# An attention kernel's last three groups in a new written order, with a second home for the context of odd tiles in the last group and the output bias laid into the output banks ahead

### What does this kernel compute?

```python
def _L0_attn_ref(x, ...):            # x is the normed input
    Q = (x @ Wq + bq); K = (x @ Wk + bk); V = (x @ Wv + bv)
    ...
    attn = softmax(Q K^T / sqrt(128) + causal mask)
    ctx = attn V                      # heads side by side, 2048 wide
    y = jax.nn.gelu(ctx @ Wo + bo, approximate=False)
    r = x + y
    return layernorm(r) * gamma + beta

xn = _layernorm(x)
s = _L0_attn_ref(xn, ...)
g = _silu(_L0_ffn_ref(xn, w_gate_up, w_down))
x = x + s * g
```

### What was edited?

The odd tiles of the last group get a context buffer of their own (cT_last), so ch no longer waits for the output product of the tile just before. The low half of tile 0 there is made in two pieces of two heads, and the output product waits for each. When the third row's result has been taken out of the output banks, VectorE copies bo into them, and the last row's products add onto it; the GELU of the last tiles then reads PSUM directly, and the steps ty are gone. Tile 3's low halves in the last group are made by VectorE (pw) instead of GpSimd (pl). One of the four last stores is issued by ScalarE. The lists of the last three groups are rewritten on all engines. In the diff old lines come first; of the lists the ends are shown.

```diff
 TENSOR_TAIL = """
...
-P3.1- S1.1 P3.2- S1.2 S2.0 S1.3 P3.3- S2.3 O0-- P2.0- S0.3 P2.1- P2.2- S0.0 S1.0 O3- S2.2 P1.0- P1.1- O2- T2.0
-T2.1 P0.0- O1- T1.1 T2.2 P3.0 O0- P3.1 P3.2 P3.3 P2.0 P2.1 T1.0 T0.0 P2.2 O3 P1.0 P1.1 O2 P0.0 O1 O0
...
+S2.0 S3.0 S3.1 S1.2 S2.2 S1.3 P3.0- O1-- S2.1 P3.1- S2.3 P3.2- S0.3 S1.0 S1.1 P3.3- S0.0 O0-- P2.0- S0.2 P2.1-
+S0.1 P2.2- O3- P1.0- T2.1 P1.1- O2- P0.0- T2.0 T2.2 T1.0 O1- P3.0 P3.1 P3.2 O0- P3.3 P2.0 P2.1 T1.1 P2.2 T0.0 O3
+P1.0 P1.1 O2 P0.0 O1 O0
 SCALAR_TAIL = """
...
-ph3.2- e3.0 e3.1 ph3.3- ch0-- ph2.0- e2.1 ph2.1- ph2.2- e1.3 e0.1 e1.1 ch3- e2.0 ph1.0- ph1.1- e1.2 ph0.0- ch2-
-e2.3 e1.0 e2.2 ch1- e0.3 e0.0 e0.2 ph3.0 ph3.1 ch0- ph3.2 ph3.3 ph2.0 ph2.1 ph2.2 ch3 ph1.1 ph0.0 ph1.0 ch2 tg3
-ch1 tg2 ch0 tg1 tg0
...
+e3.0 e3.1 e2.0 ph3.3- e1.2 e1.3 ch0-- e2.2 ph2.0- ph2.1- ph2.2- e1.1 e2.1 ch3- ph1.0- e1.0 ph1.1- ph0.0- e2.3
+ch2- ch1- e0.2 e0.0 ph3.0 ph3.1 ph3.2 ch0- e0.3 ph3.3 ph2.0 ph2.1 e0.1 ph2.2 ph1.0 ch3 ph1.1 ph0.0 ch2 tg3 ch1
+ch0 tg2 tg1 tg0
 VECTOR_TAIL = """
...
-m1.1-- cl2--- m0.2-- m1.3-- ri3-- st- tt2-- ri1-- ql0- cl1--- ri2-- ql1- tt1-- kl- nm- ql2- ri0-- ql3- m3.0-
-m3.2- tt0-- cl0--- m3.1- m3.3- c3-- tt3- cl3-- ri3- m2.2- m2.0- m2.1- c2-- m1.2- m1.0- m1.3- m2.3- m0.0- m1.1-
-m0.2- m0.3- ri2- tt2- ql3 ri1- ql2 cl2-- m0.1- kl tt1- ql0 m3.3 ri0- ql1 m3.2 cl1-- m3.0 tt0- m0.2 m3.1 m2.1
-m0.1 tt3 m1.1 cl0-- m1.3 c3- m2.0 m1.2 m2.3 ri3 m0.3 cl3- c2- m1.0 cl2- m2.2 ri1 m0.0 cl1- cl0- ri0 ri2 xn pd2.0
-pd2.1 c3 pd2.2 cl3 pd1.1 c2 pd1.0 ty3 cl2 pd0.0 ts3 ty2 cl1 ts2 ty1 cl0 ts1 ty0 to3 ts0 to2 to1 to0
...
+c3--- m3.0-- m3.3-- tt3-- ya1- cl3--- m2.3-- m2.1-- m2.0-- ri3-- m0.1-- c2--- m2.2-- m1.2-- m1.0-- cl2--- m1.1--
+m1.3-- m0.2-- m0.3-- st- tt2-- ri1-- ql3- ri2-- kl- m0.0-- cl1--- tt1-- ql0- nm- ql1- ql2- ri0-- m3.0- m3.3-
+tt0-- m3.1- m3.2- cl0--- tt3- ri3- c3-- m2.2- m2.3- m2.0- cl3-- m2.1- m1.1- m1.0- m1.2- m0.0- m1.3- m0.2- tt2-
+m0.1- m0.3- ql2 ri2- c2-- ri1- ri0- kl cl2-- tt0- ql3 tt1- ql0 ql1 m3.3 m3.2 m2.0 m3.0 cl1-- m3.1 m2.2 m1.3 m1.2
+tt3 m2.1 cl0-- m2.3 m1.1 c3- m0.3 m1.0 m0.2 cl3- m0.1 c2- ri3 ri2 ri1 m0.0 cl2- xn cl1- pw3.0 pw3.1 pw3.2 cl0-
+pw3.3 pd2.0 ri0 pd2.1 c3 pd2.2 pd1.0 cl3 c2 pd1.1 pd0.0 cl2 ts3 cl1 cl0 ts2 ts1 ts0 to1 to3 to0 to2
 POOL_TAIL = """
...
-pl2.1- pl2.2- out6- pl1.0- pl1.1- pl0.0- out7- no1 pl3.0 pl3.1 pl3.2 pl3.3 no0 tp1 tp3 tp2 tp0 tr3 tr2 tr1 tr0
...
+pl2.2-- pl1.0-- pl1.1-- pl0.0-- out0- out1- out2- out3- no0- no1- out4- out5- pl3.0- out6- out7- pl3.1- pl3.2-
+pl3.3- pl2.0- pl2.1- pl2.2- pl1.0- pl1.1- pl0.0- no1 tp2 tp1 no0 tp0 tp3 tr3 tr1 tr0 tr2
 TRANSFER_TAIL = """
...
-IR2- R0- R3 IW3 LX IR3 ST- IW2 IR2 td3 td2 td1 td0
...
+R1- W3 LX R3 IW3 ST- IR3 IW2 IR2 td1 td3 td0 td2
...
 DVE_STEPS = program(VECTOR_HEAD, VECTOR_ORDER, VECTOR_TAIL)
-POOL_STEPS = program(POOL_HEAD, POOL_ORDER, POOL_TAIL)
+BY_VECTOR = [("pl", *s[1:]) for s in DVE_STEPS if s[0] == "pw"]
+POOL_STEPS = [s for s in program(POOL_HEAD, POOL_ORDER, POOL_TAIL) if s not in BY_VECTOR]
 SP_STEPS = program(TRANSFER_HEAD, TRANSFER_ORDER, TRANSFER_TAIL)
-TILE_Y = ranks(DVE_STEPS, "ty")
 TILE_GELU = ranks(ACT_STEPS, "tg")
 TILE_VAR = ranks(DVE_STEPS, "ts")
 TILE_ROOT = ranks(POOL_STEPS, "tr")
 TILE_READY = ranks(POOL_STEPS, "tp")
 TILE_OUT = ranks(DVE_STEPS, "to")
+OTHER_QUEUE = [t for (_, t), i in TILE_OUT.items() if i == T - 1]
 RING = ring_of(PE_STEPS)
...
 PT_SPLIT = ranks(POOL_STEPS, "pl")
+LAST_SPLIT = ranks(DVE_STEPS, "pw")
 TRANSPOSED = ranks(PE_STEPS, "T")
...
     beta_g = sb("beta_g", [P, T, D], F32, late)
+    cT_last = pair("cT_last", [P, G, P], late)
     late.close()
...
         return flat_bank.rearrange("p (g a i) -> p a g i", a=BLOCKS, g=G)
+
+    def cT_of(n, t):
+
+        return cT_last if n == LAST and t % 2 else cT
+
+    def heads_of(step):
+
+        return ((0, 2), (2, 4)) if step[1:] == (LAST, 0) else ((0, 4),)
...
                 use = INV_USE["c", n, t]
-                if use > INV_BUFFERS:
-                    sp.wait_ge(ctx_scaled, use - INV_BUFFERS)
+                if n:
+                    sp.wait_ge(ctx_scaled, max(use - INV_BUFFERS, SCALED["c", n - 1, t]))
                 sp.dma_start(inv_b[use % INV_BUFFERS][:].rearrange("p a g i -> p (a g i)"),
...
                 sp.dma_start(g_v[B - 1], g_out[:]).then_inc(g_stored, 16)
+            elif kind == "td" and n in OTHER_QUEUE:
+                continue
             elif kind == "td":
...
-            act.wait_ge(tile_y, TILE_Y["ty", t])
-            nc.scalar.activation(res[:, t, :], res[:, t, :], ACT.Gelu).then_inc(tile_gelu, 1)
+            act.wait_ge(y_done, WRITTEN_OUT["O", LAST, t])
+            act.wait_ge(out_stored, 16 * (B - 1))
+            nc.scalar.activation(res[:, t, :], y_banks[t % 2][:, t // 2, :], ACT.Gelu).then_inc(tile_gelu, 1)
...
                         act.wait_ge(ctx_scaled, SCALED["c", n, t])
-                    if unit > 1:
-                        act.wait_ge(y_done, WRITTEN_OUT[("O", *UNIT_AT[unit - 1])])
-                    nc.scalar.activation(head_tokens(cT[0][:]), by_head(ctx_banks[unit % 2], n, t), ACT.Copy).then_inc(ctx_hi, 1)
+                    if (n, t) == (LAST, T - 1):
+                        act.wait_ge(proj_done, max(PROJECTED["Q", LAST, h] for h in range(G)))
+                    elif unit > 1:
+                        act.wait_ge(y_done, WRITTEN_OUT[("O", *UNIT_AT[unit - (2 if n == LAST else 1)])])
+                    nc.scalar.activation(head_tokens(cT_of(n, t)[0][:]), by_head(ctx_banks[unit % 2], n, t),
+                                         ACT.Copy).then_inc(ctx_hi, 1)
                 elif kind == "gelu":
...
         steps(ACT_STEPS[len(ACT_AHEAD):])
+        for t in OTHER_QUEUE:
+            act.wait_ge(tile_out, TILE_OUT["to", t])
+            act.dma_start(out_v[B - 1][:, t, :], res[:, t, :]).then_inc(out_stored, 16)
...
                                     ALU.add).then_inc(y_taken, 1)
-
-        def take_tile_y(t):
-            dve.wait_ge(y_done, WRITTEN_OUT["O", PERIODS - 1, t])
-            dve.wait_ge(out_stored, 16 * (B - 1))
-            nc.vector.tensor_tensor(res[:, t, :], y_banks[t % 2][:, t // 2, :], bo_row, ALU.add).then_inc(tile_y, 1)
+            if row == B - 2:
+                dve.wait_ge(y_taken, 2 * row + i + 1)
+                nc.vector.tensor_copy(y_banks[1 - i], bo_row.rearrange("p (s d) -> p s d", s=1).to_broadcast([P, 2, D])
+                                      ).then_inc(bias_there, 1)
...
                                             ALU.mult).then_inc(ctx_scaled, 1)
+                elif kind == "pw":
+                    _, n, t, j = step
+                    hi, lo = pT[(PT_USED["P", n, t, j] - 1) % PT_BUFFERS]
+                    dve.wait_ge(probsT_hi, PT_HIGH["ph", n, t, j])
+                    nc.vector.tensor_tensor(lo[:].rearrange("p (a n) -> p a n", a=BLOCKS), turned(n, t, j),
+                                            f32(hi[:]).rearrange("p (a n) -> p a n", a=BLOCKS), ALU.subtract).then_inc(last_split, 1)
                 elif kind == "pd":
...
                     dve.wait_ge(ctx_hi, CTX_HIGH["ch", n, t])
-                    nc.vector.tensor_tensor(head_tokens(cT[1][:]), by_head(ctx_banks[UNIT_OF[n, t] % 2], n, t),
-                                            head_tokens(f32_of(cT[0])), ALU.subtract).then_inc(ctx_split, 1)
+                    high, low = cT_of(n, t)
+                    for lo, hi in heads_of(step):
+                        nc.vector.tensor_tensor(head_tokens(low[:])[:, :, lo:hi],
+                                                by_head(ctx_banks[UNIT_OF[n, t] % 2], n, t)[:, :, lo:hi],
+                                                head_tokens(f32_of(high))[:, :, lo:hi], ALU.subtract).then_inc(ctx_split, 1)
                 elif kind == "va":
...
             if by_dram(n, t):
-                pe.wait_ge(probsT_split, PT_SPLIT["pl", n, t, j])
+                if ("pw", n, t, j) in LAST_SPLIT:
+                    pe.wait_ge(last_split, LAST_SPLIT["pw", n, t, j])
+                else:
+                    pe.wait_ge(probsT_split, PT_SPLIT["pl", n, t, j])
             else:
...
             if n % KV == 0 and row and t >= T - 2:
-                pe.wait_ge(y_taken, 2 * row - (1 if t % 2 else 0))
-            if n == PERIODS - 1 and t < 2:
-                pe.wait_ge(tile_y, TILE_Y["ty", t + 2])
+                if row < B - 1:
+                    pe.wait_ge(y_taken, 2 * row - (1 if t % 2 else 0))
+                else:
+                    pe.wait_ge(bias_there, T - t)
+            if n == LAST and t < 2:
+                pe.wait_ge(tile_gelu, TILE_GELU["tg", t + 2])
             for g in range(G):
+                if g and (g, G) in heads_of(step):
+                    pe.wait_ge(ctx_split, CTX_SPLIT["cl", n, t] + 1)
                 w_g = [w[:, g * KV + n % KV, :] for w in wo_s]
                 for i, (a, c) in enumerate(PASSES):
-                    last = nc.tensor.matmul(y_banks[t % 2][:, t // 2, :], cT[a][:, g, :], w_g[c],
```

(47 more changed lines are left out.)

### Where does the old version spend its time?

One profiled execution on the slowest core, in us unless ns is written; L12 is line 12 of the kernel. 1 busy time (PEld: TensorE's weight loads), 2 busy tenths in 40 slices (PEclk: granted clock), 3 DMA queues, 4 the chain that ended last, 5 costly groups with the idle time before them and its releaser, 6 DMA issues.

```text
span 621.6 us, 10684 instructions
## 1 busy us (share of the span) xinstructions
PE 602.3 (97%) x3366; PEld 522.8 (84%) x3366; DVE 475.0 (76%) x1123; ACT 431.2 (69%) x1025; POOL 299.7 (48%) x242
## 2 busy tenths in 40 slices
PE   7999999999899999999999999999999999999984
PEld 5888888888778888888989888888989888888873
DVE  6645555533897778878998788889878988998677
ACT  4434443534988787777987787698787778968752
POOL 1000000000056754554689755458985636587792
PEclk9999999999999999999999999999999999999999
DMA  8700222020388888967497978949798875678741
GB/s 263 254 5 34 69 102 67 1 67 1 121 235 241 254 226 257 244 181 211 135 238 213 290 209 214 248 134 241 194 267 248 214 233 143 193 219 231 211 137 34
DMA packets 66758, 110.01 MB, mean 177 GB/s; under 512 B 7312, under 2 KB 44816, under 8 KB 64656
## 3 DMA queue, kind: packets, MB, share of 16 engines
q1 hardware_dynamic: 66272, 109.02, 61.6%
q10 hardware_dynamic: 432, 0.33, 0.2%
HBM read 64.69 MB, written 44.63 MB: 176 GB/s over the span
## 4 chain that ended last, share of the span: by engine, by line
PE 85%; DVE 5%; DMA 4%; ACT 2%; SPq 1%; issue 1%; POOL 1%; DVEq 0%; ACTq 0%
PE bank L1113 34%; PE down_ps L1113 15%; PE down_ps L1266 13%; PE down_ps L1173 7%; PE bank L1142 7%; PE bank L1140 7%; PE bank L1224 2%; DMA probs<-p_scratch 2%; DMA raw<-in_wd 1%; DMA p_scratch<-probs 1%; POOL pT_lo L680 1%; DVE probs L1053 1%; DVE xn_b L955 1%; ACT probs L812 1%; DVE res L975 1%
## 5 line engine op out<-in xcount | busy, mean ns | idle before, releaser
L680 POOL TENSOR_TENSOR pT_lo<-probs,pT_hi 128x512 fp32r<-128x512 f32 x150 | 191.6, 1298 | 73.1 <-ACT pT_hi L822 72.2
L812 ACT ACTIVATE probs<-probs,least 128x384 f32<-128x384 f32 (+3 forms) x240 | 132.2, 554 | 31.2 <-DVE least L1030 30.4
L707 POOL TENSOR_TENSOR probs<-probs,inv 128x512 f32<-128x512 f32 (+1 forms) x30 | 44.0, 1468 | 142.9 <-DVE inv L1039 142.9
L822 ACT ACTIVATE pT_hi<-probs 128x512 fp32r<-128x512 f32 x150 | 90.9, 627 | 12.0 <-DMA probs<-p_scratch 5.4
L1053 DVE STREAM_TRANSPOSE probs<-probs 128x2048 f32<-128x2048 f32 (+3 forms) x60 | 89.6, 1494 | 1.1 <-POOL probs L707 0.7
L1030 DVE CUSTOM_DVE_ANT_1 probs<-bank,mask 128x256 f32<-128x256 f32 (+2 forms) x180 | 69.6, 419 | 16.3 <-PE bank L1113 10.0
L1266 PE MATMUL down_ps<-wo_lo,cT_hi 128*128 128x256 f32 x256 | 73.5, 287 | 3.2 <-DVE cT_lo L1078 3.2
L1266 PE MATMUL down_ps<-wo_hi,cT_lo 128*128 128x256 f32 x256 | 72.0, 281 | 0.0
L1266 PE MATMUL down_ps<-wo_hi,cT_hi 128*128 128x256 f32 x256 | 71.8, 281 | 0.0
L1113 PE MATMUL bank<-kT_lo,qT_hi 128*128 128x384 f32 (+2 forms) x192 | 66.0, 344 | 2.8 <-DVE least L1030 1.7
L1113 PE MATMUL down_ps<-pT_lo,v_hi 128*128 128x512 f32 x160 | 65.1, 407 | 3.7 <-DVE pT_lo L1073 2.0
(11 more groups left out here) (156 smaller groups left out, 1490.2 us busy)
## 6 DMA issues: line engine op xcount, KB each, us to landing
p_scratch<-probs SPq DMA_DIRECT2D x15, 1024.0 KB, 4.4
probs<-p_scratch SPq DMA_DIRECT2D x60, 256.0 KB, 4.8
p_scratch<-probs SPq DMA_DIRECT2D x15, 768.0 KB, 5.1
probs<-p_scratch SPq DMA_DIRECT2D x60, 192.0 KB, 4.3
inv_b<-i_scratch SPq DMA_DIRECT2D x32, 256.0 KB, 4.9
p_scratch<-probs SPq DMA_DIRECT2D x15, 512.0 KB, 3.0
probs<-p_scratch SPq DMA_DIRECT2D x60, 128.0 KB, 4.7
p_scratch<-probs SPq DMA_DIRECT2D x15, 256.0 KB, 4.7
```

Of the source, the lines that this page charges most:

```text
L680: nc.gpsimd.tensor_tensor(lo[:].rearrange("p (a n) -> p a n", a=BLOCKS), turned(n, t, j), f32(hi[:]).rearrange("p (a n) -> p a n", a=BLOCK ...
L707: nc.gpsimd.tensor_tensor(p, p, factor, ALU.mult).then_inc(probs_made, 1)
L812: nc.scalar.activation(p, p, ACT.Exp, bias=least[:, u, g:g + 1], scale=-1.0, accum_out=total[:, n * T + t, g:g + 1]).then_inc(exp_done, 1)
L822: nc.scalar.activation(hi[:].rearrange("p (a n) -> p a n", a=BLOCKS), turned(n, t, j), ACT.Copy).then_inc(probsT_hi, 1)
```

### What were the times without the change?

| what | value |
|---|---|
| median of three runs | 622.6 us (621.23 to 622.65) |
| the profiled execution's own time | 623.43 us |
| its span in the trace | 621.6 us |
| TensorE matmul busy | 602.3 us (97%) |
| VectorE busy | 475.0 us (76%) |
| ScalarE busy | 431.2 us (69%) |
| GpSimd busy | 299.7 us (48%) |
| TensorE busy in 500 to 622 us | 109.07 of 122 us |
| TensorE busy in 610 to 615 us | 2.98 of 5 us |

### What did the forecast say?

TensorE bounds the kernel until about 600 us; after 615 us a chain of small VectorE operations ends it. Gains 0.3 + 1.5 + 0.5 - 0.7 + 1.4 + 0.6 = 3.6 us, from 622.6 to 619.0 us, range 617.0 to 621.2.

### What happened to the run time?

About level: a run takes 0.37% less time than it did.

The changed kernel takes 620.64 us (median of 22 runs, 620.23 to 622.29) against 623.19 us for the kernel before in the same rounds. The ratio is 0.9963, 95% interval 0.9955 to 0.9972: faster by 2.3 us (1.7 to 2.8). The forecast was a gain of 3.6 us, from 622.6 to 619.0 us; 620.64 us lies inside the stated range, 617.0 to 621.2 us.

What follows compares the result with a forecast made beforehand.

Steps and rivals of the forecast that it cites:

- the second home: Last group's output products: 0.3 us of the 0.88 us wait won, and the whole 1.47 us wait.
- leaving out the last bias addition: Last chain on VectorE: the bias add of 0.42 us leaves it, 0.5 us won with its hand-over.
- statistics crowding on VectorE: End of the last group: four statistics, 1.7 us each by then, crowd on VectorE; 0.7 us taken back.
- The two copies of bo: Added to VectorE some groups earlier, where it has slack; cost nothing or a few tenths.
- moving the rewriting of xn_b ahead: Earlier groups: 4.55 us of VectorE work no longer precedes a low half TensorE awaited for 1.55 us; 1.4 us won.
- smaller gaps: Tile 3's low halves on VectorE instead of GpSimd and the new orders win perhaps another 0.6 us.
- the halving of tile 0's low half: Last group: the low half, made under tile 1's product, is halved by heads, which adds little.
- The warning that one misplaced step costs microseconds: Last three groups: a misplaced VectorE step costs a wait up to 4.5 us, giving 624.5 us; slower given 0.06.

### Why was the prediction right in direction and too large?

The forecast was 622.6 to 619.0 us; measured were 620.64 us and a ratio of 0.9963, a gain of 2.3 us where 3.6 was forecast. The time lies inside the stated range of 617.0 to 621.2 us.

- **The main cause is the second home, a second buffer for the context of the last group's odd tiles.** Put into the kernel before with nothing else but the order of the last steps that goes with it, it gave a ratio of 0.9979 (0.9970 to 0.9988), 1.3 us; taken out of the changed kernel it cost 1.4 us (0.9986, 0.9977 to 0.9995, instead of 0.9963). TensorE's waits of 0.88 and 1.47 us before its last two output products became 0.32 us and nothing. The prediction had this mechanism and nearly its size: it counted 0.3 and 1.5 us, and the waits shrank by 0.56 and 1.47 us. What is left of the first is, as it said, VectorE's work on tile 3's statistics.
- **What is given back at the end was sized too small.** The prediction counted 0.5 us won by leaving out the last bias addition and 0.7 us lost to statistics crowding on VectorE, 0.2 us lost in all. In the traces the time from TensorE's last product to the end of VectorE's last operation went from 3.82 to 4.49 us, 0.67 us lost. VectorE runs without a pause from 608.85 to 616.10 us, so behind the products its own work sets the end. With the additions of bo put back there that time was 5.37 us, 0.88 us more: two additions of 0.42 us count, not one. The Trainium skill, page "PSUM — Partial Sum Buffer", section "Engine vs sequencer instructions", says that the queues of ScalarE, VectorE and GpSimd are strict FIFO. The trace agrees: VectorE's operations after 608.85 us follow the order of its list, and the last tile's statistics wait for those ahead of them.
- **The two copies of bo were not free.** They were said to fall where VectorE has slack and to cost nothing or a few tenths, and the sum took them as nothing. VectorE was busy 18.07 of the 20 us from 520 to 540 us in the kernel before. One copy (526.77 us, 0.69 us long) stands right ahead of a low half that TensorE awaits, and TensorE waits 0.57 us there; with bo added tile by tile instead, that wait is absent. What the two steps together, bo out of the end and bo laid ahead, brought was too small to be measured: the ratio is 0.9951 (0.9935 to 0.9967) with bo added tile by tile and 0.9963 (0.9955 to 0.9972) with the copies.
- **The gain of the new order was oversized.** The prediction counted 1.4 us for moving the rewriting of xn_b ahead and 0.6 us for smaller gaps. TensorE's waits in the groups ahead of the last two products did go from 3.97 to 2.09 us, with the 1.55 us wait gone and a 0.91 us wait behind xn_b's new place. But with one home and the bias by tile, so that little more than the order and tile 3's low halves on VectorE remained, the kernel was only 0.5 us faster than before (ratio 0.9992, 0.9980 to 1.0004). In its trace all of TensorE's waits together are 2.0 us shorter than before; of that, TensorE's busy time for the same matmuls takes back 0.9 us, and VectorE's work behind the last product 0.6 us. Why TensorE was busy longer is not shown. Nor were the halving of tile 0's low half and the store issued by ScalarE tried alone.
- **The warning that one misplaced step costs microseconds was right, though it did not come true in this change.** Its sum does not come out: a wait of 4.5 us on top of 619.0 us is 623.5 us, not 624.5. With the rewriting of xn_b back in its late place and tile 3's low halves on GpSimd, the rest as changed, the kernel took 625.46 us, 1.0040 of before: TensorE waited 1.91 us for GpSimd's low halves and 2.21 us behind xn_b. It lost about 1.7 us more (an estimate) in a way that the prediction did not have: after the first of these waits its granted clock was 1.2 instead of 2.4 GHz for some 3.4 us. Why it fell is not shown; behind the 2.21 us wait it stayed at 2.4 GHz. With only the low halves back on GpSimd the ratio was 0.9986 (0.9971 to 1.0001), as large a loss as that of the second home, though its interval touches the changed kernel's; the 2.21 us wait behind xn_b was gone, but the clock fell there as well, after a wait of 2.43 us. In the changed kernel's trace no wait after 500 us is longer than 0.91 us, and the clock stays at 2.4 GHz until its last product.

### What carries over to other kernels?

Where one buffer makes two units of work take turns at the end of a kernel, a second one is worth the waits that it removes, less what the engine behind then has queued up: add up that engine's operations from the point where it stops pausing, and count every one of them, not the last tile's chain. Preparing something ahead to shorten the end only helps if the place that it moves to has a pause as well; look at what stands next in that engine's list. In a hand-written order a moved long step changes which wait it causes, so read the wait at its new place before counting the old one as won. And read the granted clock behind a long wait of TensorE: here waits of 1.91 and 2.43 us were each followed by about 3.4 us at half the clock, some 1.7 us lost by estimate, while one of 2.21 us was not.

### What did the runs show of the hardware that was not expected?

The operations that rewrite xn_b, four for each row, are alike, 128x256 each, yet they took between 0.4 and 1.95 us, and their lengths follow GpSimd's operations beside them. All of this line in the changed kernel (min/median/max ns):

```profile
L977 DVE TENSOR_SCALAR xn_b<-x_b,norm x16: 400/636/1952, 258.1 to 592.8; 128x256 f32<-128x256 f32 x16
```

The last four of them, merged in one row here, stand beside these operations of GpSimd:

```profile
589.40 1.89 POOL L722 TENSOR_TENSOR probs_last<-probs_last,inv 128x1024 f32<-128x1024 f32 x1
589.49 4.17 DVE L977 TENSOR_SCALAR xn_b<-x_b,norm 128x256 f32<-128x256 f32 x4
591.25 0.78 POOL L708 TENSOR_TENSOR beta_g<-g_b,rowc 128x256 f32<-128x256 f32 x1
591.99 0.78 POOL L709 TENSOR_TENSOR gamma_g<-g_b,rowc 128x256 f32<-128x256 f32 x1
592.73 0.77 POOL L711 TENSOR_TENSOR beta_g<-beta_g,x_b 128x256 f32<-128x256 f32 x1
```

The first, at 589.49, took 1.95 us and ended 0.15 us after GpSimd's 1.89 us operation; the three others took 0.82 us each beside operations of 0.78 us. Without those three on GpSimd (in the kernel with tile 3's low halves on GpSimd ahead of the factors, and not yet begun) the last three took 0.40 us each and the four together 2.92 us instead of 4.17, and the wait of 0.91 us behind them was gone. So GpSimd's preparation of the last tiles' factors cost TensorE 0.9 us by way of VectorE.

In that same kernel the factors come later and meet other operations of VectorE:

```profile
608.32 0.68 DVE L1107 TENSOR_TENSOR cT_lo<-down_ps,cT_hi 128x512 fp32r<-128x512 f32 x1
608.34 0.76 POOL L708 TENSOR_TENSOR beta_g<-g_b,rowc 128x256 f32<-128x256 f32 x1
609.73 0.76 POOL L711 TENSOR_TENSOR beta_g<-beta_g,x_b 128x256 f32<-128x256 f32 x1
609.82 0.94 DVE L1005 TENSOR_TENSOR res<-res,xn_b 128x256 f32<-128x256 f32 x1 [0.82 <-ACT res L801]
```

The first of VectorE's, which reads PSUM (down_ps) and one tensor of SBUF, keeps its 0.68 us; the second, with both inputs in SBUF, takes 0.94 us instead of 0.42. The Trainium skill, page "GPSIMD Engine Reference", section "1. Specifications", says that GpSimd shares its SBUF interfaces with VectorE, with contention for VectorE's instructions in a two-port mode or with two SBUF inputs. The rows of res<-res,xn_b agree with the second condition. The operations on xn_b have one large input, so only the first condition could fit them, and no row here shows the mode.
